# Message weights applied to gathered rows inside the edge-maximum rounds of a graph network, instead of to the node table between rounds

**Profiler page.** The page is one execution under the profiler, slowest core; times in us unless marked ns, Lnnn a source line. Parts: engine busy times, 40 slices in busy tenths (PEclk is TensorE's granted clock), DMA queues, the critical chain, the costliest instruction groups (busy, mean ns, idle before and its releaser), DMA issues.

```text
span 7958.2 us, 157896 instructions
## 1 busy us (share of the span) xinstructions
PE 5154.5 (65%) x26211; PEld 3864.1 (49%) x26211; DVE 4170.6 (52%) x10205; ACT 696.8 (9%) x2118; POOL 5879.6 (74%) x6298
## 2 busy tenths in 40 slices
PE   2444444445344444344677888889897888888888
PEld 2333333334333333333555666666675566666666
DVE  5444444445433333333555666566565566666666
ACT  2000000001000000000311111111121111111112
POOL 6777777776777777777677777777766777777776
PEclk7555555556555555555678888888787888888888
DMA  3222222222222222222244444444424444444443
GB/s 93 42 42 42 42 42 42 42 42 47 54 42 42 42 42 42 42 42 42 48 94 92 99 97 95 95 100 95 97 68 97 89 100 100 95 94 98 96 95 79
DMA packets 362599, 554.74 MB, mean 70 GB/s; under 512 B 239558, under 2 KB 239558, under 8 KB 336996
## 3 DMA queue, kind: packets, MB, share of 16 engines
q0 software_dynamic: 192512, 296.08, 19.3%
q1 hardware_dynamic: 140096, 245.62, 14.0%
q10 hardware_dynamic: 29220, 5.74, 1.8%
HBM read 522.04 MB, written 24.87 MB: 69 GB/s over the span
## 4 chain that ended last, share of the span: by engine, by line
POOL 43%; issue 21%; PE 12%; ACTq 9%; DMA 9%; SPq 3%; DVE 3%; ACT 1%; DVEq 0%; POOLq 0%
POOL rows L457 43%; DMA rows<-table,src_sb 8%; ACTq L572 5%; PE ps L721 3%; PE ps L719 2%; PE ps L700 2%; ACTq L314 2%; ACTq L286 2%; PE ps L743 2%; SPq L286 2%; PE ps L826 1%; DVE comp L950 1%; PE ps L732 1%; SPq L314 1%; DMA arena<-in_eat 0%
## 5 line engine op out<-in xcount | busy, mean ns | idle before, releaser
L457 POOL DMA_INDIRECT rows<-table,src_sb x6016 | 5686.3, 945 | 1935.3 <-issue 1790.5
L700 PE MATMUL ps<-arena,rows 128*98 128x128 f32 (+1 forms) x5992 | 1444.8, 419 | 2090.2 <-DMA rows<-table,src_sb 1549.5
L700 PEld LDWEIGHTS ps<-arena,rows 128*98 128x98 f32 (+1 forms) x5992 | 1204.8, 269 | 2351.1 <-issue 1587.8
L950 DVE TENSOR_TENSOR comp<-comp,ps 98x128 f32 (+1 forms) x3128 | 894.6, 286 | 2107.1 <-PE ps L700 1782.4
L965 DVE TENSOR_TENSOR_SCAN arena<-arena,ps 96x512 f32<-96x512 f32 x782 | 996.9, 1275 | 753.6 <-PE ps L721 728.2
L976 DVE COPY comp<-ps 96x128 f32 x3128 | 895.4, 286 | 776.5 <-PE ps L743 429.8
L719 PE MATMUL ps<-arena,we 32*96 32x512 f32 x1564 | 1001.0, 723 | 382.5 <-DMA rows<-table,src_sb 255.8
L721 PEld LDWEIGHTS ps<-ident,rows 128*96 128x96 f32 x6040 | 833.7, 193 | 710.5 <-issue 710.5
L743 PE MATMUL ps<-arena 128*96 128x128 f32 x6256 | 1000.9, 313 | 182.5 <-ACT arena L517 180.8
L933 DVE TENSOR_TENSOR arena<-ps,meta 128x512 f32<-128x512 f32 x1564 | 1050.4, 672 | 22.8 <-issue 18.9
L721 PE MATMUL ps<-ident,rows 128*96 128x128 f32 x6040 | 1026.1, 323 | 0.0
(11 more groups left out here) (106 smaller groups left out, 1497.9 us busy)
## 6 DMA issues: line engine op xcount, KB each, us to landing
side<-table SPq DMA_DIRECT2D x15360, 0.4 KB
side<-table ACTq DMA_DIRECT2D x14336, 0.4 KB
arena<-flags SPq DMA_DIRECT2D x194, 768.0 KB
rows<-table,src_sb POOLq DMA_INDIRECT x6016
arena<-in_eat SPq DMA_DIRECT2D x194, 256.0 KB
table<-arena SPq DMA_DIRECT2D x56, 336.0 KB, 2.8
out<-xs SPq DMA_DIRECT2D x13, 336.0 KB
tail<-table SPq DMA_DIRECT2D x256, 0.4 KB
```

Source lines behind the costliest of these rows:

```text
L457: pool.indirect_dma_start(rows[:, g % RING, j, 0:D], None, tables[r][:, :], bass.IndirectOffsetOnAxis(src_sb[:, c:c + 1], 0)).then_inc(lan ...
L700: m = pe.matmul(ps[0:w, at + k * P:at + (k + 1) * P], got[k][:, 0:w], hot[:, j % HOTS, k, :], start=True, stop=True)
L950: dve.tensor_tensor(win, win, ps[0:w, of:of + P], ALU.add).then_inc(folded[r], 1)
```

**Timings so far.**

| | before |
|---|---|
| median of 3 runs, us | 7963.32 (7957.93 to 7970.31) |
| profiled execution, its own time / span, us | 7959.91 / 7958.2 |
| GpSimd busy / TensorE busy / VectorE busy / ScalarE busy, us | 5879.6 / 5154.5 / 4170.6 / 696.8 |
| last gather of round 3 starts, to the end of the span, us | 7874.49 to 7958.2 |
| granted TensorE clock (1 = full), 2100 to 3700 us (sums) | 0.52 |
| granted TensorE clock, 4100 to 5800 us (maxima) | 0.82 |
| TensorE busy, 4100 to 5800 us | 1466.30 of 1700 us |

**Task.**

```python
h = jnp.maximum(_layernorm(x, axis=-1), 0.0)
neigh1 = mean_agg(h)                  # segment_sum(h[src], dst) / max(degree, 1)
neigh2 = mean_agg(neigh1)
x = x + 0.5 * neigh1 + 0.5 * neigh2
h = jnp.maximum(_layernorm(x, axis=-1), 0.0)

def _egnn_conv(x, src, dst, edge_attr, W_msg, W_edge, W_root, b):
    msg = x[src] @ W_msg + edge_attr @ W_edge
    agg = jax.ops.segment_max(msg, dst, num_segments=x.shape[0])   # -inf -> 0
    return agg + x @ W_root + b

c1 = leaky_relu(_egnn_conv(h, src, dst, edge_attr, W1_msg, W1_edge, W1_root, b1))
c2 = leaky_relu(_egnn_conv(c1, src, dst, edge_attr, W2_msg, W2_edge, W2_root, b2))
return x + c2
```

**Modification.** The tables of both rounds of maxima hold h itself. In an edge stage the gathered rows are transposed on TensorE (`turn_rows`), ScalarE copies the 96x512 result into the upper partitions of `feed` above the 32 rows of edge features, and one product with the stacked weights `wme` (128x96) gives the messages. The projection in the node stages is gone, these stages are lagged and double-buffered in PSUM, and in round 1 VectorE, not ScalarE, copies the turned windows. Edge features and flags come in units of 2 groups in 3 buffers (before: 4 groups, 2 buffers). One-hots and running maxima have 3 buffers, not 4. A round of maxima has 12 groups by single-row DMAs, not 13; ScalarE issues 8 rows a group, not 9, SyncE loads the registers for 16 rows at a time, not 32. The loops over sweeps are unrolled.

```diff
-PAIR = 18
-PLAN = ... {r: {0: (53, 56, 7), 1: (62, 64, 6)} for r in (2, 3)}
+PAIR = 16
+SIDES |= {r: {0: [55, 110, 164, 219, 274, 330, 383], 1: [70, 146, 223, 298, 374]} for r in (2, 3)}
...
-                used = picked[r] if r in sums else rows_ps[r]
+                used = picked[r] if r in sums else turned[r]
...
+                def copy_rows(g):
+                    act.wait_ge(turned[r], g + 1)
+                    at = g % UNIT * W
+                    act.copy(feed[0:D, g // UNIT % UNITS, at:at + W], ps[0:D, EDGE_ROWS:EDGE_ROWS + W]).then_inc(turned_sb[r], 1)
...
+                def edge_maxima():
+                    ahead = None
+                    copy_rows(0)
+                    for g in range(GROUPS):
+                        own_part(g // RING, g % RING)
+                        if g + 1 < GROUPS:
+                            copy_rows(g + 1)
+                        copy_running(g)
+                        ahead = fetch_pair(g, ahead)
+                    own_part(SWEEPS - 1, RING - 1)
...
-                    pe.matmul(ps[0:D, at:at + W], we[D:P, r - 2, :], fe[D:P, u, q * W:(q + 1) * W], start=True, stop=False)
-                    for k in range(GRP):
-                        m = pe.matmul(ps[0:D, at + k * P:at + (k + 1) * P], got[k][:, 0:D], ident[:, :],
-                                      start=False, stop=(k == GRP - 1))
-                    m.then_inc(rows_ps[r], 1)
+                def turn_rows(g, i, j, seen, here):
+                    got = gathered(g, i, j, seen, here)
+                    if g:
+                        pe.wait_ge(turned_sb[r], g)
+                    for k in range(GRP):
+                        at = EDGE_ROWS + k * P
+                        m = pe.transpose(ps[0:D, at:at + P], got[k][:, 0:D], ident[:, :])
+                    m.then_inc(turned[r], 1)
+                def product(g):
+                    ...
+                    pe.wait_ge(turned_sb[r], g + 1)
+                    pe.matmul(ps[0:D, at:at + W], wme[:, r - 2, :], feed[:, u, q * W:(q + 1) * W],
+                              start=True, stop=True).then_inc(rows_ps[r], 1)
...
                     for j in range(n):
                         g = i * RING + j
-                        rows_of(i, g, j, seen, here)
-                        own_part(i, j)
-                        if after(g, 1):
-                            back(g - 1, j - 1)
-                        if after(g, 2):
-                            pick(g - 2, j - 2)
+                        if g:
+                            product(g - 1)
+                            if g >= 2:
+                                pick(g - 2)
+                        turn_rows(g, i, j, seen, here)
+                        if g:
+                            back(g - 1)
...
-                        for j in range(CHUNK):
-                            m = pe.transpose(ps[0:D, TRANS + j * P:TRANS + (j + 1) * P], root[:, (q * CHUNK + j) * D:(q * CHUNK + j + 1) * D], ident[:, :])
-                        m.then_inc(ht_ps[r], 1)
...
-                        for j in range(CHUNK):
-                            m = pe.matmul(ps[:, PROD + j * P:PROD + j * P + D], hT[:, qs, j * P:(j + 1) * P],
-                                          wcat[0:D, r - 1, 0:D], start=True, stop=True)
-                        m.then_inc(prod[r], 1)
```

More of the change, by code:

```diff
@@ L24 @@
 RING = 8
-UNIT = 4
-HOTS = 4
-SCANS = 4
+UNIT = 2
+UNITS = 3
+HOTS = 3
+SCANS = 3
 BLOCK = 32
-PAIR = 18
-PLAN = {r: {0: (50, 48, 8), 1: (44, 48, 8)} for r in (0, 1)} | {r: {0: (53, 56, 7), 1: (62, 64, 6)} for r in (2, 3)}
+HALF = BLOCK // 2
+PAIR = 16
+SIDES = {r: {0: list(range(50, 390, 48)), 1: list(range(44, 390, 48))} for r in (0, 1)}
+SIDES |= {r: {0: [55, 110, 164, 219, 274, 330, 383], 1: [70, 146, 223, 298, 374]} for r in (2, 3)}
 SWEEPS = -(-GROUPS // RING)
@@ L35 @@
 REST = E - P * WHOLE
-SIDES = {r: {e: list(range(first, first + step * n, step)) for e, (first, step, n) in PLAN[r].items()} for r in PLAN}
-ASIDE = {r: {g: (e, b) for e in SIDES[r] for b, g in enumerate(SIDES[r][e])} for r in PLAN}
+ASIDE = {r: {g: (e, b) for e in SIDES[r] for b, g in enumerate(SIDES[r][e])} for r in SIDES}
 LISTS = {(0, 0): 32, (1, 0): 32, (0, 1): 64, (1, 1): 64, (2, 0): 96, (3, 0): 96, (2, 1): 112, (3, 1): 112}
@@ L50 @@
 ROUNDS = 4
-ARENA = 10112
+ARENA = 10464
 BANK = 512
@@ L54 @@
 PREP_ALL = 21
-PREP_MAX = 25
-assert CHUNK * CHUNKS == TILES and CHUNKS % 2 == 0 and RING == 2 * UNIT and UNIT < LAST < RING
+PREP_MAX = 24
+assert CHUNK * CHUNKS == TILES and CHUNKS % 2 == 0 and LAST == RING - 1 and GROUPS % UNIT == 1
 assert GRP * (GROUPS - 1) < WHOLE and REST > 0
@@ L59 @@
 assert all(len(ASIDE[r]) == sum(map(len, SIDES[r].values())) for r in ASIDE) and ENDING < 64 and len(SIDES[2][0]) <= 16
-assert 6 * COLS <= TILES * D and N < NPAD
+assert 6 * COLS <= TILES * D and N < NPAD and 2 * SWEEPS == TILES
 def known(q):
@@ L194, in gnn @@
         ids = ps[:, IDS:IDS + P]
[L197 to L208, removed]
+        SPREAD, TURNED = (4 * BANK, 6 * BANK), (0, 2 * BANK)
+        EDGE_ROWS, OWN = 5 * BANK, GRP * D
+        PE_LAG = {0: 2, 1: 1, 2: 2, 3: 2}
+        LAGS = {0: 1, 1: 2, 2: 1, 3: 1}
+        POOL_HOTS = {0: 3, 1: 7, 2: 4, 3: 4}
+        rounds, sums, maxima = range(ROUNDS), (0, 1), (2, 3)
         s_dst, s_next, s_src, s_w = sem("dst_in"), sem("next_dst_in"), sem("src_in"), sem("weights_in")
@@ L261, in came, with sweeps, side_rows @@
             return 16 * sum(min(WHOLE - g * GRP, GRP) for k in range(r) for g in range(slot, GROUPS, RING) if g not in ASIDE[k])
[L263 to L283, removed]
+        def sweeps(r, body):
+            for i in range(SWEEPS):
+                seen = {seat: sum(g // RING < i and g % RING == seat for g in ASIDE[r]) for seat in range(RING)}
+                body(i, RING if i < SWEEPS - 1 else LAST, seen, {g % RING: ASIDE[r][g] for g in ASIDE[r] if g // RING == i})
+        def side_rows(engine, r, e, b, q, n):
+            k, p0 = q // P, q % P
             at = LISTS[r, e] + b
-            for p, byte in enumerate(numbers(engine.engine, low[at:at + 1, h * BLOCK:(h + 1) * BLOCK], (N - 1) * (4 * D)), p0):
+            for p, byte in enumerate(numbers(engine.engine, low[at:at + 1, q:q + n], (N - 1) * (4 * D)), p0):
                 engine.dma_start(side[p:p + 1, e, k, 0:D].bitcast(U8), row_of(r, byte)).then_inc(side_in[r, e][k], 16)
@@ L306, in side_sums @@
                     engine.wait_ge(picked[r], SIDES[r][e][b - 1] + 1)
-                for h in range(W // BLOCK):
-                    side_rows(engine, r, e, b, h)
+                for q in range(0, W, BLOCK):
+                    side_rows(engine, r, e, b, q, BLOCK)
             if e == 0:
@@ L361, in load_units, with unit @@
+                        sp.dma_start(table_view(tables[r + 1], k), nout[:, s] if r == 0 else chunk(root, k)).then_inc(tstored[r + 1][s], 16)
             def load_units(r):
[L363 to L367, removed]
+                def unit(t):
+                    u, n = t % UNITS, min(UNIT, GROUPS - t * UNIT)
+                    if t >= UNITS:
+                        sp.wait_ge(scanned[r], (t - UNITS + 1) * UNIT)
+                    at = slice(t * (UNIT * W), t * (UNIT * W) + n * W)
+                    sp.dma_start(flag_u[:, u, 0:n * W],
@@ L376, in load_units @@
-                t = 2
+                t = 0
                 for b, g in enumerate(SIDES[r][0]):
-                    first = t
+                    first = (SIDES[r][0][b - 1] + 1) // UNIT + 2 if b else UNITS - 1
+                    while t < first:
+                        unit(t)
+                        t += 1
                     if b:
[L380 to L389, removed]
+                        sp.wait_ge(turned[r], SIDES[r][0][b - 1] + 1)
+                    share = (g - 2) // UNIT - first
+                    for t in range(first, first + share):
+                        unit(t)
+                        for h in range((t - first) * (W // HALF) // share, (t - first + 1) * (W // HALF) // share):
+                            side_rows(sp, r, 0, b, h * HALF, HALF)
+                    t += 1
@@ L510, in _, with copy_running @@
             for r in range(ROUNDS):
-                def copy_running(g, slot):
+                def copy_rows(g):
+                    act.wait_ge(turned[r], g + 1)
+                    at = g % UNIT * W
+                    act.copy(feed[0:D, g // UNIT % UNITS, at:at + W], ps[0:D, EDGE_ROWS:EDGE_ROWS + W]).then_inc(turned_sb[r], 1)
+                def copy_running(g):
                     act.wait_ge(runT_ps[r], g + 1)
-                    if after(g, SCANS):
+                    if g >= SCANS:
@@ L531, in own_part @@
[L531 to L541, removed]
@@ L543, in extract, with root_tile, own, stage @@
-                def extract(i, n):
-                    ahead = None
-                    for j in range(n):
-                        g = i * RING + j
-                        own_part(i, j)
-                        if after(g, 1):
```

(97 more changed lines are left out.)

249 lines of the change are left out of this document (87 added, 162 removed).

**Estimate beforehand.** GpSimd's gathers were taken to bound all four rounds, 7.5 ms of the 7.96. Savings of 22 and 12 us between rounds, less 10 us for added gathers, gave -24 us: 7940 us predicted, range 7900 to 8020.

**Outcome.** New time over old: 0.9909, so faster.

The changed kernel takes 7891.9 us (median of 6 runs, 7891.17 to 7894.09), the kernel before 7965.12 us beside it (6 runs, 7957.8 to 7971.65). The ratio is 0.9909, 95% interval 0.9896 to 0.9922: faster by 73 us, outside the predicted range of 7900 to 8020 and three times the 24 us forecast.

What follows compares the result with a forecast made beforehand.

Steps and rivals of the forecast that it cites:

- 84 us from last gather to end: Stage after round 2: without projection products, copies and tail it becomes like the one after round 3, 22 us less.
- The 12 us after round 1: Stage between rounds 1 and 2: layer norm stays, VectorE takes the window copy; estimated 12 us less.
- The 10 us for eight more gathers: Maxima rounds: lists serve 12 groups, not 13, so 4 more gathers each; 8 x 1.25 = 10 us added.
- ScalarE should just keep up: Maxima rounds: ScalarE's issues, copies and register loads take 4.3 to 5 us of a group's 4.98 on GpSimd.
- the strongest way to the other side: Maxima rounds: ScalarE at 5.3 us a group loses about 50 us a round, time near 8040; slower overall given 0.25.
- TensorE gets lighter: Inside maxima rounds: rows turned by transposes instead of eight passes against ident, which took 1026 us in both rounds.

**Why the prediction was wrong.**

**The forecast.** 24 us less than before, from 22 in the node stage after round 2, 12 in that after round 1, and 10 us back for eight more gathers; measured were 73 us less by the medians, 65.4 by the spans. The direction and the place (between the rounds) were right. The main cause of the measured time is the node stages of rounds 1 and 2, 44.0 of 65.4 us: the projection left them, and with it the PSUM banks that had kept them serial. Two runs show it. With one pair of banks, and TensorE without lag, put back into these stages of the changed kernel, the projection staying out, they took 36.0 us more (102.2 and 74.5 against 85.3 and 55.4 us) and the kernel 7925.93 us, ratio 0.9949 against 0.9909. With the projection taken out of the kernel before and nothing else, they gave 18.1 us, 1.4 of it after round 1, and the kernel was at 0.9984. The two sizes sum to more than 44.0 since each is measured with the other condition different: in round 2, taken one after the other in the kernel before, it was 16.7 by the work and 12.9 by the second bank pair. So after round 1 the freed banks were nearly all of the gain, and after round 2 the order decides which is larger. There the gain goes with the clock. In each of the 14 chunks of a node stage TensorE turns the windows and then spreads them with products; a spread took 3.2 to 3.3 us at half clock and 1.7 to 1.9 at full, and without the projection the stage was shorter, the fewer ran at half clock: 9 of them and 74.5 us with one pair in the changed kernel, 5 and 66.4 with one pair in the kernel before, 2 and 55.4 with two pairs in the changed kernel, 1 and 53.5 with two pairs in the kernel before.

**The step that failed: "84 us from last gather to end" as the measure of the new stage after round 2.** The prediction took the stage of round 3 of before as it stood, and put nothing for round 3 itself. But 20.8 of those 83.7 us were not node stage: they were a drain, the time in which TensorE worked off what it had behind the last gather, and the change shortened the drains as well, from 24.1 to 11.9 us in round 2 and from 20.8 to 11.8 in round 3. From last gather to next first gather, round 2 came to 67.3 us, not 85: 8.9 us less than the model in the drain, and 7.5 us less in the node part (55.4 against 62.9); besides, from 107.2 to 83.7 us it is 23.5 less, not 22. Forecast and spans differ by 41.4 us: 17.9 in the stage after round 2, 9.0 in the drain of round 3, where the prediction had no term at all, 11.1 in the edge stages, 4.3 in the stage after round 1, 2.6 in the last node stage, less 3.5 at the start.

**What shortened the drains** is shown in part. With SyncE's last list moved from group 389 to 383 in the kernel before, they were 16.2 and 15.9 us, 12.8 less in sum, below the 19.1 to 24.1 of all six drains before an unchanged edge stage. There TensorE had waited 4.13 and 3.41 us for the last unit of edge features, loaded behind SyncE's row issues, and then run a group at half clock. With edge features in units of 2 groups, 3 buffers, the drains were 21.4 and 17.5 us; this took the same wait away, so that the two gains must not be added. With the transposes in the changed kernel put back to products they were 12.6 and 12.6: TensorE's lighter load was worth 1.5 us of 21.2. How the changed kernel gets from some 16 us to 12 was not tested; in its trace TensorE waits 0.70, 1.22 and 1.76 us for gathered rows before three of the last turns of round 2, so it has no backlog.

**The 12 us after round 1** were 16.3. Taking the work out alone gave 1.4 us there: without the projection the chunks still came 5.0 to 8.2 us apart, at half clock and at full, since the engines waited in turn, and TensorE, with 58 of 100 us busy, was granted 0.57 of full clock where before it had 0.84. That VectorE takes over the window copy had a part in the forecast; with one bank pair and the projection out the stage took 100.2 us with the copy on ScalarE and 102.2 with it on VectorE, so no gain of it is shown, and with two pairs it was not tried.

**The 10 us for eight more gathers** were charged, but came back: the edge stages of the maxima changed by -1.3 and +0.2 us. GpSimd had waited on TensorE in these stages, 6.3 and 4.9 us beyond the 0.30 us between any two gathers, and after the change this is 0.1 us in either. The prediction had no term for these waits. Smaller units in the kernel before removed 7.4 of the 11.2 us; the transposes did nothing here, as with products in their place the edge stages were 1889.4 and 1889.4 us against 1889.6 and 1889.7. What removed the other 3.8 us was not tested; that a ring slot now comes free when its rows are turned, before edge features are needed, is a candidate.

**The argument that ScalarE should just keep up** (4.3 to 5 us a group against GpSimd's 4.98) held, and the strongest way to the other side, ScalarE falling behind at 5.3 us a group, didn't happen: TensorE's idle time before the product from 4200 to 5700 us was put down to ScalarE's copy for 21 us in all, and GpSimd's excess waits vanished. "TensorE gets lighter" was right too (5154.5 to 4511.2 us) and of nearly no worth.

**What to carry to other kernels.**

Before forecasting a stage by a like one elsewhere in the trace, cut off what the previous stage left behind: from the last item of the bound engine to the first instruction of the stage proper. When work is taken out of a stage, ask which banks or buffers it held: here they let chunk k+1 be turned while chunk k was spread, and going back to one pair cost 36.0 us where taking the work out alone had given 18.1. A TensorE that gets less to do but keeps its waits may be granted half clock; before calling a pace the price of a wait, look for the same step at the other clock level in the same stage.

**What the runs showed of the hardware.**

- With half of TensorE's instructions gone and its waits left, part of the chunks became slower: 5.30 us at a spread of 3.30 us, against 4.75 us with the projection at 1.80; others took 3.39 us. Granted clock of that stage 0.74, at one of two levels by instruction (1.2 GHz for the 3.30 us, 2.4 for the 1.80), against 0.89.
- An idle stretch at the end of an edge stage cost more than itself: behind a wait of 4.13 us for edge features TensorE took 5.94 us to the next group, behind one of 3.41 us 5.92, against 3.28 without a wait.
- More work brought a higher clock: with products in place of transposes the stretch from 4200 to 5700 us had 0.95, not 0.89, and GpSimd's pace was unmoved. The Trainium skill, in "TensorE: Matmul & The Clock Gate", Part 4, states that a transpose-mode instruction doesn't count as activity for the clock the way a matmul does. The trace agrees as far as it goes, 0.89 with transposes and 0.95 with products, but the products are also more work, and no run here parts the two.
- A gather took 944 ns (median) in four of the profiled executions and 947 in the other four, also of kernels whose gathers are alike: over 6016 gathers 18 us, as much as most single edits here moved. The cause is open.
- At full clock a group's four transposes took 0.60 to 0.64 us and four products 1.04 to 1.11 us, 1.7 times. The Trainium skill, "TensorE: Matmul & The Clock Gate", Terms, calls transpose mode four times as fast for FP32; the measurement decides.
